# Attention row maxima: one mask addition and one maximum for both heads of a shared bank

## The chip, the cores and the metric

One core of one Trainium2 chip. The metric is device time in microseconds for one execution of the whole program. Smaller is better. Engines are named as in the profile: PE (TensorE matmuls), PEld (its weight loads), DVE (VectorE), ACT (ScalarE), POOL (GpSimd), SP (SyncE).

## The reference, cut to what matters

A transformer block on x of 4 batches x 1024 rows x 512 features: layer norm and modulation, attention with 16 heads of 32, a gated residual, then a second layer norm and a mixture-of-experts feed-forward. The change is in the attention:

```
scores = einsum('bsnh,btnh->bnst', k, q) / sqrt(32)
scores = triu(scores) + -10000.0 * tril(ones, k=-1)
attn   = softmax(scores, axis=2)
out    = einsum('bnkq,bknh->bqnh', attn, v)
```

The softmax needs, for each of 1024 rows and each head, the maximum of the scores that the triangular mask leaves.

## The kernel before, in words

The attention phase handles one batch after the other (a loop over three, and the fourth written out behind it). In a batch it computes the values (L701), then goes through eight pairs of heads. For each pair there are two passes over the scores.

**First pass, the maxima.** 128 rows of scores at a time (eight row tiles, qt 7 down to 0) come from PE into one of three ring banks of PSUM (`m_scores`, L727), up to 512 columns per bank. DVE reduces each bank to a row maximum (`m_reduce`, L511) and so sets the bank free (semaphore `m_red`). The list MUSES (L49) has 20 such banks for a pair, numbered 0 to 19. Where a row tile needs at most 256 columns in a bank, both heads share it: banks 10 (qt 5, 256 columns for each head), 13 (qt 4, 128), 18 (qt 1, 256) and 19 (qt 0, 128). All four hold the diagonal and must be masked; the mask tile is zero but for its last 128 columns. A masked maximum is one fused custom instruction per head that adds the mask, writes the sum back into the bank and keeps a running maximum (L519), and a second one that reads the maximum out (READ_ACCUMULATOR, recorded on the same line).

**Order.** PE, DVE, ACT and POOL each have their work written out by hand in one order. The maxima of pair p+1 are spread over the first nine of the twelve steps of pair p's second pass (M_DUE, L61). Step 8 brings banks 18 and 19. Then DVE turns the 20 maxima into a table S (`m_rows`, L527: five small operations, L531 to L540, each waiting for the one ahead of it), and PE transposes S in step 10 (`m_transpose`, L736; matmuls at L743) after waiting for `s_ready`. Because PE works in order, all that follows in step 10 and later stands behind that wait. ACT copies the transposed maxima into the operand stack (L397).

**Second pass.** Scores (L757), exponentials on ACT (L408), a triangle cut on POOL (L313), and the weighted sum of the values on PE (L777). In pairs 0, 2 and 4 DVE also makes the low parts of the next projections (L506; the projections on PE are L723, and they too take ring banks). In pairs 2, 4 and 6 DVE also takes reciprocals (L548), one behind each of eight maxima. The maxima of pair 0 are made among the values' matmuls, before the first second pass.

Of the kernel before, what the change touches and what calls it, by code (L numbers as in the profile page):

```python
# [4 lines left out]
P = 128  # L5
# [22 lines left out]
def attention_phase(nc, K):  # L28
# [7 lines left out]
    ALU, ACT, AX = mybir.AluOpType, mybir.ActivationFunctionType, mybir.AxisListType  # L36
    NPAIR = H // 2
# [3 lines left out]
    CH = 512  # L41
# [7 lines left out]
    MUSES = []  # L49
    for qt in reversed(range(NT)):  # L50
        first = min((qt + 1) * P, CH)
        rest = (qt + 1) * P - first
        for n, k0, part in ((first, 0, 0), (rest, CH, 1)):
# [4 lines left out]
            else:  # L58
                MUSES += [((e,), qt, k0, n, part) for e in range(2)]
    NM = len(MUSES)  # L60
    M_DUE = [min(NM, -(-NM * (s + 1) // M_STEPS)) for s in range(NST)]  # L61
    MT_AT = M_STEPS + 1
    P_AT = (0, 2, 4, 6)
# [5 lines left out]
    def first_maxima(quarter):  # L69

        done = lambda q: NM * min(max(q - M_FROM, 0), M_TO - M_FROM) // (M_TO - M_FROM)
        return range(done(quarter), done(quarter + 1))
# [3 lines left out]
    def take(kind, kept=None):  # L76

        z = next(z for z in longest_free if z != kept)
        longest_free.remove(z)
        longest_free.append(z)  # L80
        ring.append(kind)
        bank_at.append(z)
        return z
# [19 lines left out]
    for p in range(NPAIR - 1):  # L103
        for s in range(NST):
            for _ in range(M_DUE[s] - (M_DUE[s - 1] if s else 0)):
                take("m")
# [13 lines left out]
    with ctx:  # L120
        sb = lambda n, s, d=f32: ctx.enter_context(nc.sbuf_tensor(n, s, d))
        sem = lambda n: ctx.enter_context(nc.semaphore(n))
# [17 lines left out]
        mx = sb("mx", [P, 2, NT, 2])  # L140
# [47 lines left out]
        t_done, h_ready, hhi_ready, hlo_ready = sem("t_done"), sem("h_ready"), sem("hhi_ready"), sem("hlo_ready")  # L188
        v_done, v_ready = sem("v_done"), sem("v_ready")
        p_done, p_hi, p_lo = sem("p_done"), sem("p_hi"), sem("p_lo")  # L190
        m_done, m_red, mstep, s_ready = sem("m_done"), sem("m_red"), sem("mstep"), sem("s_ready")
        mt_done, mt_ready = sem("mt_done"), sem("mt_ready")
        sc_done, exp_done, pv_done, tri_done = sem("sc_done"), sem("exp_done"), sem("pv_done"), sem("tri_done")
# [7 lines left out]
        def bank_of(kind, n):  # L201
            return rb[bank_at[positions[kind][n]]]
# [6 lines left out]
        def stk_count(b, s, pairs):  # L209

            mine = lambda n: len(range(s, n, NSLOT))
            return b * (mine(NPAIR) * STACKED) + mine(pairs) * STACKED + PRIMED
# [264 lines left out]
        def _(dve):  # L477
# [23 lines left out]
            def p_low(b, hg, some):  # L501
                for n in some:
                    which, c = n // 2, n % 2
                    bank = bank_of("p", 4 * hg + n)
                    dve.wait_ge(p_hi, b * 16 + 4 * hg + n + 1)
                    nc.vector.scalar_tensor_tensor(st[:, 2 * which + 1, c * CH:(c + 1) * CH], bank[:, :],  # L506
                                                   K.bias[:, which * KC + hg:which * KC + hg + 1],
                                                   st[:, 2 * which, c * CH:(c + 1) * CH].bitcast(f32),
                                                   ALU.add, ALU.subtract).then_inc(p_lo, 1)

            def m_reduce(b, p, n):  # L511
                heads, qt, k0, w, part = MUSES[n]
                bank = bank_of("m", NM * p + n)
                dve.wait_ge(m_done, b * NPAIR * NM + p * NM + n + 1)
                if k0 <= qt * P < k0 + w:
                    apart(dve)
                    for x_, e in enumerate(heads):
                        o = bank[:, x_ * w:(x_ + 1) * w]
                        last = nc.vector.tensor_tensor_reduce(out=o, in0=o, in1=K.mask[:, CH - w:CH], scale=1.0, scalar=MASKED,  # L519
                                                              op0=ALU.add, op1=ALU.max, accum_out=mx[:, e, qt, part:part + 1])  # L520
                    last.then_inc(m_red, 1)
                else:
                    nc.vector.tensor_reduce(mx[:, heads[0]:heads[-1] + 1, qt, part],  # L523
                                            bank[:, 0:len(heads) * w].rearrange("p (e k) -> p e k", e=len(heads)),
                                            AX.X, ALU.max).then_inc(m_red, 1)

            def m_rows(b, p):  # L527

                base = b * NPAIR * 3 + p * 3
                dve.wait_ge(m_red, b * NPAIR * NM + (p + 1) * NM)  # L530
                nc.vector.tensor_tensor(mx[:, :, 4:NT, 0], mx[:, :, 4:NT, 0], mx[:, :, 4:NT, 1], ALU.max).then_inc(mstep, 1)  # L531
# [27 lines left out]
            def batch(b, more):  # L559
                p_low(b, 0, range(4))  # L560
                for n in range(NM):
                    m_reduce(b, 0, n)
                m_rows(b, 0)
                for p in range(NPAIR - 1):
                    n = r = 0
                    for s in range(NST):
                        while n < M_DUE[s]:
                            m_reduce(b, p + 1, n)
                            n += 1
                            if p % 2 == 0 and p >= 2 and s >= PV_LAG and r < 2 * RPC:  # L570
                                o_recip(b, p - 2 + r // RPC, [r % RPC])
                                r += 1
                        if p % 2 == 0 and p + 2 < NPAIR and s in P_AT:
                            p_low(b, (p + 2) // 2, [P_AT.index(s)])
                        if s == MT_AT:
                            m_rows(b, p + 1)
                if more:
                    layer_norm(b + 1)
                for n in (NPAIR - 2, NPAIR - 1):
                    o_recip(b, n, range(RPC))  # L580
                dve.wait_ge(mod2_in, b * 32 + 32)
                for j in range(NT):
                    bank = bank_of("w", j)
                    dve.wait_ge(w_done, b * NT + j + 1 + PRIMED)
                    dve.wait_ge(x1_out[j % 2], b * (NT // 2 * 16) + (j // 2) * 16 + PRIMED)
                    nc.vector.tensor_tensor(u[:, j % 2, :], bank[:, :], ga_bc[:, :], ALU.mult).then_inc(u_ready, 1)
                    if more:
                        split(b + 1, j)
# [81 lines left out]
        def _(pe):  # L670
# [56 lines left out]
            def m_scores(b, p, n):  # L727

                heads, qt, k0, w, part = MUSES[n]
                bank = bank_for(b, "m", NM * p + n)  # L730
                for x_, e in enumerate(heads):
                    last = nc.tensor.matmul(bank[:, x_ * w:(x_ + 1) * w], K.stk[0:96, p % NSLOT, 0, e, qt * P:(qt + 1) * P],  # L732
                                            K.stk[0:96, p % NSLOT, 1, e, k0:k0 + w], start=True, stop=True)
                last.then_inc(m_done, 1)
# [54 lines left out]
            def batch(b, more):  # L789
# [13 lines left out]
                for p in range(NPAIR):  # L803
                    n = 0
                    for s in range(NST):
                        scores(b, p, s)
                        if p + 1 < NPAIR:
                            if s == 0:
                                pe.wait_ge(stk_in[(p + 1) % NSLOT], stk_count(b, (p + 1) % NSLOT, p + 2))
                            while n < M_DUE[s]:  # L810
                                m_scores(b, p + 1, n)
# [56 lines left out]
def apart(eng):  # L868

    eng.nop(nofuse=True)  # L870
# [6 lines left out]
def program_a(nc, K, ctx):  # L877
    f32, f32r, bf16 = mybir.dt.float32, mybir.dt.float32r, mybir.dt.bfloat16
    sb = lambda n, s, d=f32: ctx.enter_context(nc.sbuf_tensor(n, s, d))
    K.ident = sb("ident", [P, P])  # L880
    K.expo = sb("expo", [P, 4])
    a = ExitStack()
    with a:
        sb = lambda n, s, d=f32: a.enter_context(nc.sbuf_tensor(n, s, d))
        K.whi = sb("whi", [P, KC, 3 * D], f32r)
        K.wlo = sb("wlo", [P, KC, 3 * D], f32r)
        K.wo = sb("wo_sb", [P, KC, D])
        K.bias = sb("bias", [P, 3 * KC])
        K.mask = sb("mask", [P, 512])
        K.V = sb("V", [P, NT * D + DH])  # L890
        K.S = sb("S", [P, NT, 64])
        with nc.sbuf_tensor("raw_lead", [P, 4 * S], f32):
            with nc.sbuf_tensor("wraw", [P, KC, 3 * D], f32) as K.wraw, nc.sbuf_tensor("wmod_c", [P, KC, D], f32) as K.wmod_c:
                pass
        K.stk = sb("stk", [P, NSLOT, 2, 2, S], f32r)
        attention_phase(nc, K)
# [7 lines left out]
CH = 512  # L904
# [1196 lines left out]
```

## Time and profile before

| what | us |
|---|---|
| median of three runs | 2076.98 (2072.25 to 2081.24) |
| the profiled execution | 2075.09 |
| its span, first to last instruction | 2073.3 |
| mean granted TensorE clock | 0.963 of full speed |

The attention phase fills about the first 1200 us of the span. A timeline row gives start, length, engine, line, operation, output<-input and, in brackets, the idle time of the engine ahead of it and who ended that idle time. A row with xN merges N instructions. A row of DVE can begin before the row ahead of it has ended.

### The profile page before, as it was taken

What the parts mean: (1) busy time and instruction counts of PE and PEld (TensorE: products, weight loads), DVE (VectorE), ACT (ScalarE), POOL (GpSimd) and SP (SyncE); (2) the same over time, 40 slices, a digit from 0 to 9 for tenths busy, and PEclk for the clock granted to TensorE, in tenths of its full rate; (3) what the DMA queues carried; (4) which work ended last, traced back from release to release, by engine and by line L of the source; (5) the groups of instructions that cost most, each with busy time, mean ns of one, the idle gap of its engine ahead of it and who ended that gap; (6) DMA issues with size and microseconds to landing.
All of it is one profiled execution on the core that took longest, in us unless ns stands there. A gap on an engine that the chain in (4) does not pass through costs nothing. (4 is left out here: it accounts for less than half of the span.)

```text
span 2073.3 us, 34791 instructions
## 1 busy us (share of the span) xinstructions
PE 1827.8 (88%) x9955; PEld 1164.0 (56%) x9956; DVE 1251.2 (60%) x3015; ACT 846.6 (41%) x1408; POOL 682.6 (33%) x770
## 2 busy tenths in 40 slices
PE   4999999999989999999999965999999959999980
PEld 1655535655436555446555424777777747888860
DVE  6456666456675566664566528555556746675577
ACT  4254563255553355552455613212222224545541
POOL 3011134011143011151011153445454579540076
PEclk8999999999999999999999986999999979999995
DMA  6222312322404222413222124222222377654399
GB/s 244 62 62 62 84 40 73 77 54 55 123 1 121 46 50 57 108 49 84 62 62 52 31 94 161 92 97 96 87 84 78 111 269 248 223 169 151 135 359 315
DMA packets 105978, 229.61 MB, mean 111 GB/s; under 512 B 22576, under 2 KB 22576, under 8 KB 105824
## 3 DMA queue, kind: packets, MB, share of 16 engines
q1 hardware_dynamic: 89824, 175.30, 28.5%
q0 software_dynamic: 14848, 50.34, 7.1%
q10 hardware_dynamic: 1152, 2.10, 0.3%
q8 instruction: 74, 1.21, 0.2%
q14 instruction: 80, 0.66, 0.1%
HBM read 111.22 MB, written 66.12 MB: 86 GB/s over the span
## 5 line engine op out<-in xcount | busy, mean ns | idle before, releaser
L408 ACT ACTIVATE pr<-sc 128x1024 f32<-128x1024 f32 (+3 forms) x384 | 307.9, 811 | 245.4 <-PE sc L757 242.6
L313 POOL TENSOR_SCALAR_AFFINE_SELECT pr<-pr 128x256 f32<-128x256 f32 x256 | 105.8, 413 | 888.0 <-ACT pr L408 887.8
L777 PE MATMUL O<-pr,V 128*32 128x512 f32 (+3 forms) x3072 | 327.0, 499 | 15.3 <-ACT oD L420 15.3
L519 DVE CUSTOM_DVE_ANT_0 ring<-ring,mask 128x512 f32<-128x512 f32 (+3 forms) x512 | 242.1, 510 | 70.9 <-PE ring L732 67.7
L523 DVE TENSOR_REDUCE mx<-ring 128x1 f32<-128x512 f32 x256 | 170.8, 679 | 165.8 <-PE ring L732 163.8
L757 PEld LDWEIGHTS sc<-stk 128*128 128x128 f32 x768 | 115.0, 188 | 239.1 <-ACT pr L408 140.2
L757 PE MATMUL sc<-stk 128*128 128x512 f32 (+3 forms) x768 | 240.4, 395 | 0.9 <-ACT stk L397 0.9
L732 PE MATMUL ring<-stk 96*128 96x512 f32 (+3 forms) x768 | 204.9, 355 | 17.9 <-DMA stk<-st 6.3
L732 PEld LDWEIGHTS ring<-stk 96*128 96x128 f32 x768 | 134.9, 189 | 63.4 <-DVE mx L519 14.4
L548 DVE RECIPROCAL oD<-oD 128x128 f32<-128x128 f32 x128 | 117.5, 934 | 29.9 <-ACT oD L420 29.9
L506 DVE SCALAR_TENSOR_TENSOR st<-ring,bias,st 128x512 fp32r<-128x512 f32 x64 | 48.1, 751 | 143.6 <-ACT st L382 143.1
L1863 PE MATMUL ue<-wup_e,xhi_e 128*128 x316 | 126.6, 423 | 3.7 <-DVE xlo_e L1805 3.7
L777 PEld LDWEIGHTS O<-pr,V 128*32 128x32 f32 x3072 | 61.0, 108 | 111.5 <-issue 75.0
L1965 POOL DMA_INDIRECT g_f<-ys,slots x64 | 71.5, 1118 | 150.5 <-POOLq L1675 131.3
L786 PE MATMUL ring<-wo_sb,oT 128*128 128x512 f32 x256 | 114.3, 593 | 6.2 <-POOL oT L320 6.2
L723 PE MATMUL ring<-hhi,whi 128*128 128x512 f32 x256 | 105.4, 412 | 11.9 <-DVE mx L523 11.0
L1246 ACT ACTIVATE relu<-up 128x512 f32<-128x512 f32 x56 | 33.5, 599 | 195.3 <-PE up L1576 195.3
L382 ACT ACTIVATE st<-ring,bias 128x512 fp32r<-128x512 f32 x64 | 44.1, 689 | 168.8 <-PE ring L723 168.8
L1805 DVE TENSOR_TENSOR xlo_e<-tx,xhi_e 128x512 fp32r<-128x512 f32 x79 | 54.5, 689 | 85.8 <-ACT xhi_e L1777 79.4
L1883 PE MATMUL de<-wdn_e,ahi_e 128*128 x316 | 106.1, 417 | 0.0
L723 PE MATMUL ring<-hhi,wlo 128*128 128x512 f32 x256 | 101.6, 397 | 0.0
L723 PE MATMUL ring<-hlo,whi 128*128 128x512 f32 x256 | 100.8, 394 | 0.0
(293 smaller groups left out, 3799.1 us busy)
## 6 DMA issues: line engine op xcount, KB each, us to landing
stk<-st SPq DMA_DIRECT2D x384, 128.0 KB, 2.4
x_e<-xs SPq DMA_DIRECT2D x79, 256.0 KB, 2.6
ys<-y_e SPq DMA_DIRECT2D x79, 256.0 KB, 2.1
xt<-in_L_attn_x_dram SPq DMA_DIRECT2D x16, 512.0 KB, 6.3
st<-in_L_attn_x_dram SPq DMA_DIRECT2D x32, 256.0 KB, 2.8
x1d<-pr SPq DMA_DIRECT2D x32, 256.0 KB, 2.1
raw_e<-in_L_ffn_w_up_dram POOLq DMA_DIRECT2D x16, 512.0 KB, 5.1
raw_e<-in_L_ffn_w_down_dram POOLq DMA_DIRECT2D x16, 512.0 KB, 6.0
```

The costliest lines, as they stand in the source:

```text
L313: nc.gpsimd.affine_select(out=t, in_=t, compare_op=ALU.is_ge, fill=0.0, base=0, pattern=[[0, 2], [1, P]], channel_multiplier=-1).then_inc( ...
L408: nc.scalar.activation(pr[:, g % PRB, :, off:], sc[g % 2][:, :, off:], ACT.Exp, scale=SCALE).then_inc(exp_done, 1)
L519: last = nc.vector.tensor_tensor_reduce(out=o, in0=o, in1=K.mask[:, CH - w:CH], scale=1.0, scalar=MASKED, op0=ALU.add, op1=ALU.max, accum_ ...
L523: nc.vector.tensor_reduce(mx[:, heads[0]:heads[-1] + 1, qt, part], bank[:, 0:len(heads) * w].rearrange("p (e k) -> p e k", e=len(heads)), ...
L548: last = nc.vector.reciprocal(t, t)
L723: last = nc.tensor.matmul(bank[:, :], w_[:, k, cols], x_(k), start=(t == 0), stop=(t == len(terms) - 1))
L732: last = nc.tensor.matmul(bank[:, x_ * w:(x_ + 1) * w], K.stk[0:96, p % NSLOT, 0, e, qt * P:(qt + 1) * P], K.stk[0:96, p % NSLOT, 1, e, k0 ...
L757: last = nc.tensor.matmul(sc[g % 2][:, e, off:], K.stk[:, p % NSLOT, 1, e, i * P:(i + 1) * P], K.stk[:, p % NSLOT, 0, e, c * CH + off:(c + ...
L777: last = nc.tensor.matmul(O[row:row + 32, off:], V[:, col:col + DH], pr[:, g % PRB, e, off:], start=(i == 0), stop=(i == 4 * c + 3))
L786: last = nc.tensor.matmul(bank[:, :], oT[:, k, t * P:(t + 1) * P], K.wo[:, k, :], start=(k == 0), stop=(k == KC - 1))
L1863: both = lambda: nc.tensor.matmul(ub[s % 2][:, :], xhi[:, s % 2, k, :], part(wup, at, 2 * EI, w), start=(k == 0), stop=(k == KC - 1), skip ...
L1883: last = nc.tensor.matmul(db[s % 2][:, :], a_[:, s % 2, k, :], part(wdn, (2 * k + h) * D, D, w_down), start=(n == 0), stop=(n == len(terms ...
```

## The change

In `m_reduce`, for the four banks of a pair that both heads share, one `tensor_tensor` adds the last 128 columns of the mask to the last 128 columns of each of the two heads (a broadcast of the mask over the heads, 256 columns in all, written back into the bank). It signals a new semaphore `m_masked`. DVE waits for that and then takes one `tensor_reduce` with the maximum over both heads (2 x w columns, two results). The instruction without work ahead of the fused form (`apart`) falls away in this branch. Banks with one head are handled as before.

```diff
+    SHARED = [n for n, (heads, qt, k0, w, part) in enumerate(MUSES) if len(heads) == 2 and k0 <= qt * P < k0 + w]
...
+        m_masked = sem("m_masked")
...
                 dve.wait_ge(m_done, b * NPAIR * NM + p * NM + n + 1)
-                if k0 <= qt * P < k0 + w:
+                if k0 <= qt * P < k0 + w and len(heads) == 2:
+                    both = bank[:, 0:2 * w].rearrange("p (e k) -> p e k", e=2)
+                    nc.vector.tensor_tensor(both[:, :, w - P:w], both[:, :, w - P:w],
+                                            K.mask[:, CH - P:CH].unsqueeze(1).broadcast_to([P, 2, P]), ALU.add).then_inc(m_masked, 1)
+                    dve.wait_ge(m_masked, b * (NPAIR * len(SHARED)) + p * len(SHARED) + SHARED.index(n) + 1)
+                    nc.vector.tensor_reduce(mx[:, 0:2, qt, part], both, AX.X, ALU.max).then_inc(m_red, 1)
+                elif k0 <= qt * P < k0 + w:
                     apart(dve)
                     for x_, e in enumerate(heads):
                         o = bank[:, x_ * w:(x_ + 1) * w]
```

## Rows read from the trace of the kernel before

**Rows 1.** The page, busy time (share of the span) and count of each engine.

```profile
PE 1827.8 (88%) x9955; PEld 1164.0 (56%) x9956; DVE 1251.2 (60%) x3015; ACT 846.6 (41%) x1408; POOL 682.6 (33%) x770
```

**Rows 2.** Windows, first batch: busy PE, PEld, DVE, ACT, POOL; clock; DMA share; GB/s.

```profile
80.00:345.00 265.00, 249.95 (x1488) 129.65 (x1488) 173.63 (x446) 134.08 (x203) 61.09 (x101) 1.00 0.25 64
```

**Rows 3.** Waits of PE: line <- releaser: us in total, times, longest us.

```profile
PE O L777 <- ACT oD L420: 15.3, 24, 1.4
PE ring L743 <- issue: 12.8, 28, 0.5
```

**Rows 4.** Timeline, PE, around the transposition of one pair.

```profile
424.86 0.51 PE L757 MATMUL sc<-stk 128*128 128x256 f32 x2
425.82 1.04 PE L743 MATMUL ring<-ident,S 128*64 128x128 f32 x8 [0.45 <-issue]
...
430.87 0.74 PE L757 MATMUL sc<-stk 128*128 128x512 f32 x2
...
433.81 1.06 PE L777 MATMUL O<-pr,V 128*32 128x512 f32 x8 [0.28 <-ACT oD L420]
```

**Rows 5.** Timeline, DVE, the same pair: banks 18 and 19 and the table.

```profile
423.43 0.43 DVE L519 CUSTOM_DVE_ANT_0 ring<-ring,mask 128x256 f32<-128x256 f32 x1 [0.71 <-PE ring L732]
...
424.16 0.14 DVE L519 DVE_READ_ACCUMULATOR2_ANT mx<- 128x1 f32 x1
424.16 0.33 DVE L519 CUSTOM_DVE_ANT_0 ring<-ring,mask 128x128 f32<-128x128 f32 x1
...
424.66 0.14 DVE L519 DVE_READ_ACCUMULATOR2_ANT mx<- 128x1 f32 x1
424.84 0.17 DVE L531 TENSOR_TENSOR mx<-mx 128x8 f32<-128x8 f32 x1
...
425.54 0.18 DVE L540 TENSOR_TENSOR S<-negm,mhi 128x16 f32<-128x16 f32 x1
```

**Rows 6.** Lines by form, DVE: busy us, mean ns | idle before <-releasers.

```profile
L523 DVE TENSOR_REDUCE mx<-ring 128x1 f32<-128x512 f32 x256 | 170.8, 679 | 165.8 <-PE ring L732 163.8
...
L519 DVE CUSTOM_DVE_ANT_0 ring<-ring,mask 128x256 f32<-128x256 f32 x128 | 51.7, 445 | 21.4 <-PE ring L732 21.4
...
L506 DVE SCALAR_TENSOR_TENSOR st<-ring,bias,st 128x512 fp32r<-128x512 f32 x64 | 48.1, 751 | 143.6 <-ACT st L382 143.1
...
L519 DVE CUSTOM_DVE_ANT_0 ring<-ring,mask 128x128 f32<-128x128 f32 x128 | 35.6, 320 | 2.6 <-PE ring L732 2.6
L1809 DVE TENSOR_TENSOR h_e<-ue,cross_e 128x256 f32<-128x256 f32 x79 | 33.5, 424 | 36.4 <-ACT cross_e L1781 36.4
```

**Rows 7.** Timeline, DVE: a maximum and the independent instruction behind it.

```profile
409.38 0.69 DVE L523 TENSOR_REDUCE mx<-ring 128x1 f32<-128x512 f32 x1 [0.85 <-PE ring L732]
409.99 0.42 DVE L519 CUSTOM_DVE_ANT_0 ring<-ring,mask 128x256 f32<-128x256 f32 x1
```

**Rows 8.** Timeline, ACT, behind the transposition of rows 4.

```profile
429.57 1.30 ACT L408 ACTIVATE pr<-sc 128x256 f32<-128x256 f32 x2
431.65 1.02 ACT L408 ACTIVATE pr<-sc 128x1024 f32<-128x1024 f32 x1 [0.78 <-PE sc L757]
```

**Rows 9.** Timeline, PE, pair 2 of the second batch, step 6.

```profile
473.82 0.63 PE L732 MATMUL ring<-stk 96*128 96x512 f32 x2
474.52 0.50 PE L723 MATMUL ring<-hhi,whi 128*128 128x512 f32 x1
```

**Rows 10.** Timeline, DVE, the same step: bank 13.

```profile
473.89 0.27 DVE L519 CUSTOM_DVE_ANT_0 ring<-ring,mask 128x128 f32<-128x128 f32 x1
...
474.33 0.14 DVE L519 DVE_READ_ACCUMULATOR2_ANT mx<- 128x1 f32 x1
```

**Rows 11.** Timeline, PE, first batch: among the values, pair 6, pair 7.

```profile
86.90 1.03 PE L732 MATMUL ring<-stk 96*128 96x512 f32 x2
...
282.83 0.44 PE L732 MATMUL ring<-stk 96*128 96x128 f32 x2 [0.74 <-DVE mx L519]
...
299.50 1.06 PE L777 MATMUL O<-pr,V 128*32 128x512 f32 x8 [1.18 <-ACT oD L420]
```

## The prediction

> **What bounds the kernel now.** I read the page first. PE is busy for 88% of the span, DVE for 60% [rows 1]. Then the windows, because an average over phases says little. In the first batch's attention PE works 249.95 us of 265, DVE 173.63, and the clock is at full speed [rows 2]. So PE sets the pace there and DVE has a third of its time free. A saving of DVE time alone would change nothing, and a loss of DVE time is free, except where PE stands waiting for DVE. The next view is therefore PE's waits. Two are regular. The transposition of the maxima waits 28 times, 12.8 us in all, so 0.46 us each [rows 3]: seven pairs in each of four batches. The view calls the releaser "issue", but the timelines name it. PE's last scores end at 425.37, and the transposition starts at 425.82 after 0.45 us of nothing [rows 4]. On DVE the last operation on the table ends at 425.72 [rows 5]. So PE waits for DVE's chain from banks 18 and 19 through the table, and those two banks are among the four that the change touches. Here DVE is the bound of a PE-bound stage.
>
> **What the four edits cost on DVE.** The row lengths mislead. By length a masked maximum of 256 columns is 445 ns plus 140 ns for its read-out, and one of 128 is 320 plus 140 [rows 5, 6]. But the read-out and the next maximum both start at 424.16 [rows 5]: the read-out overlaps what follows. I therefore count from start to start. Bank 18 (two heads of 256) takes 424.16 - 423.43 = 0.73 us. Bank 19 (two of 128) takes 424.66 - 424.16 = 0.50. The read-out's end at 424.80 and a gap of 0.04 bring the table to its start at 424.84: the chain is 1.41 us long.
>
> The new chain, operation by operation. The addition works on 256 columns, half read from and written to a ring bank, the mask from SBUF. The nearest row is L1809, also a `tensor_tensor` of 256 columns with one PSUM input: 0.42 us [rows 6]. The wait for its own result I take as 0.04, like the gap between the last read-out and L531 [rows 5]. The maximum over 2 x 256 columns has the size of L523, 0.68 us [rows 6]. What follows without depending on it starts 409.99 - 409.38 = 0.61 after its start [rows 7]. The maximum over 2 x 128 I take as 0.42: L519 loses 445 - 320 = 125 ns for 128 columns [rows 6], hence some 0.25 for 256, and 0.68 - 0.25 = 0.43. The chain becomes 0.42 + 0.04 + 0.61 for bank 18, 0.42 + 0.04 + 0.42 for bank 19 and 0.04 to the table: 1.99 us. That is **0.58 us longer**, although it has half as many rows. The reason is in the columns: the fused form passes 768 columns through DVE, the new one 256 + 512 + 256 + 256 = 1280, and it must wait twice for itself.
>
> The bounds. If dependent operations overlapped as independent ones do, a row of 512 would cost 0.61 and one of 256 0.36, and the chain would be 0.36 + 0.61 + 0.36 + 0.36 = 1.69: 0.28 longer. I see no way to zero or a gain, since this leaves the columns alone. From above, the addition could be as slow as L506, which takes 0.75 for 512 columns [rows 6], hence 0.50 for 256, and the maxima over two heads slower by the same 0.08; with waits of 0.08 the chain is 0.58 + 4 x 0.08 + 2 x 0.04 = 0.98 longer. I take 0.58, since L1809 is the same operation at the same size.
>
> The Trainium skill (VectorE: DVE Perf Modes, "The DRAIN you can't avoid") has the next operation begin only when the pipe is empty, and its table of rules advises a smaller number of operations. By that, row lengths would add up: 2 x 585 = 1170 ns against 424 + 679 = 1103 for bank 18, and 2 x 460 = 920 against about 850 for bank 19, so that the chain would become 0.14 us shorter. The trace disagrees where it can be seen, with the two starts at 424.16 [rows 5]; it is one of the rivals below.
>
> **What the other engines make of it.** The transposition starts later by the whole 0.58, since PE is already waiting there, and everything behind it on PE moves. Does some later wait swallow it? ACT is the candidate: 24 times PE waits for ACT's copy of the output [rows 3], for example 0.28 us at 433.81 [rows 4]. But ACT's exponential ahead of that copy has itself waited 0.78 us for the scores that PE began at 430.87 [rows 4, 8]. So ACT follows PE here, and the delay passes through. ACT's earlier exponentials, at 429.57, run back to back [rows 8]; they hide none of it on PE. In pairs 0 to 5 I count the full 0.58: 6 x 0.58 = 3.48 us a batch. Behind pair 6's transposition PE waits 1.18 us for ACT [rows 11], as pair 7 has no maxima to make and ACT falls behind; there I count half, 0.3, between 0 and 0.58. Pair 0's own transposition, among the values, shows no wait (28 waits for 32), and I take its cover as enough; without cover it is 0.58 a batch more.
>
> **Banks 10 and 13** set PE back in three places. In pairs 2 and 4 a projection needs bank 13's place. PE's work ahead of it ends at 474.45, and it starts at 474.52, right behind the read-out's end at 474.47 [rows 9, 10]. There is no slack: bank 13 takes 474.47 - 473.89 = 0.58 until it is free, and 0.42 + 0.04 + 0.42 = 0.88 after the change, so 0.30 each, 0.60 a batch. In pair 6 PE waits 0.74 us for bank 10 [rows 11], with DVE in arrears because of the reciprocals: the start-to-start cost rises from 0.73 to 1.07, so 0.34 a batch. Among the values two maxima's matmuls take 1.03 us together [rows 11]: the second waits for bank 10, which comes free after 0.42 + 0.04 + 0.68 = 1.14 instead of 424.30 - 423.43 = 0.87 (bank 18 as its pattern, rows 5), so 0.27 a batch. In the odd pairs I found no wait for these banks, and with neither projections nor reciprocals DVE is idle before banks 18 and 19, so I count nothing; were that cover missing, three pairs would lose 0.34 each. The instruction without work that falls away is worth nothing that the rows show. No DMA, no queue of SP or POOL and no ACT instruction moves by itself. Behind DVE's new wait stand only its own next maxima, counted above.
>
> **The sum.** A batch loses 3.48 + 0.3 + 0.60 + 0.34 + 0.27 = 4.99 us, four batches 20.0. The profiled execution took 2075.09 us, 1.8 more than its span. That gives 2095.1, and on the median of the runs, 1.9 above it, **2097 us**, 1.0% slower. With the chain's bounds (0.28 and 0.98 in place of 0.58) the loss scales to 20.0 x 0.48 = 9.7 and 20.0 x 1.69 = 34 us: 2087 to 2111.
>
> **The rivals.** *Not slower: ACT swallows the delay.* If the exponentials behind each transposition were bound by ACT's own order (copies of the maxima, then three exponentials), the 24 delays would land in the wait for ACT's output copy. It decides from the point where ACT is never idle between the transposition and that copy. The 1.18 us of pair 7 speak for it, the 0.78 us of ACT's idle time against [rows 8, 11]. Only the banks' 1.21 us a batch would be left: 2077 + 4.8 = 2082 us, no change that can be told. *DVE becomes the bound.* Each pair gets 2 x 0.34 for banks 10 and 18 and 2 x 0.30 for 13 and 19, 1.28 us, over 32 pairs 41 us of DVE time; if PE paid all of it, 2118. Against it stands a third of idle time on DVE [rows 2]. *The change doesn't lengthen the chain.* If the rows' lengths told the real cost, the chain would be 0.14 shorter and 24 waits shorter with it: 2077 - 3.4 = 2073.6 us. This is the result that the skill's rule on the drain would give.
>
> **How the numbers follow.** The forecast has 0.74, ACT swallowing it 0.16, DVE as the bound 0.06, the shorter chain 0.04. About 0.5% (10.4 us) is what a measurement of this kernel can tell from no change. The forecast's low end lies just at that, so 0.03 of it counts as "same". Slower: 0.71 + 0.06 = 0.77. Same: 0.03 + 0.16 + 0.03 = 0.22. Faster: 0.01. For 8 in 10 the range takes the forecast's bounds, less the far part of the upper one, and some of the first rival: 2083 to 2109.
>
> **What would show it.** In the changed kernel's profile, L743 should still be waited for 28 times, at about 1.04 us each (29 us in all) and not 0.46. DVE's time from the start of bank 18 to L531 should be near 1.99 us. The addition should show about 0.42 us and the maxima 0.68 and 0.42. The projection of rows 9 should show a wait of about 0.3 us, and pair 6 one of 1.1. If L743's wait grows and the total doesn't, the delay went into another wait, and PE's wait for L420 must have shrunk. The prediction is wrong if operations that wait for each other overlap, if the addition is far from L1809, or if PE's stall moves without cost.

## The result and the profile after

The changed kernel takes 2099.16 us (median of four runs, 2093.53 to 2100.81), the kernel before 2076.52 us beside it. The ratio is 1.0106, with a 95% interval of 1.0085 to 1.0127: slower by 17.7 to 26.4 us. The forecast was 2097 us. The profiled execution of the changed kernel is the shortest of its four: 2093.53 us, with a span of 2091.8. Its lines stand some eight numbers higher: the addition is L519, the maximum over both heads L522, the fused form L527, the table L539 to L548, the transposition L751.

The page's busy times, as in [rows 1]: PE's is the same, DVE's is 27.5 us longer, with 256 instructions fewer.

```profile
PE 1826.6 (87%) x9955; PEld 1163.0 (56%) x9956; DVE 1278.7 (61%) x2759; ACT 849.0 (41%) x1408; POOL 680.1 (33%) x770
```

PE's waits by line, as in [rows 3]. The transposition still waits 28 times, now 28.8 us instead of 12.8; the wait for ACT's output copy is what it was.

```profile
PE ring L751 <- issue: 28.8, 28, 1.2
PE O L785 <- ACT oD L422: 15.3, 24, 1.4
```

DVE's timeline for the pair of [rows 5]. From bank 18's start to the table's there are 430.80 - 428.81 = 1.99 us, before 1.41.

```profile
428.81 0.43 DVE L519 TENSOR_TENSOR ring<-ring,mask 128x256 f32<-128x256 f32 x1 [0.60 <-PE ring L740]
429.27 0.69 DVE L522 TENSOR_REDUCE mx<-ring 128x2 f32<-128x512 f32 x1
429.88 0.42 DVE L519 TENSOR_TENSOR ring<-ring,mask 128x256 f32<-128x256 f32 x1
430.34 0.43 DVE L522 TENSOR_REDUCE mx<-ring 128x2 f32<-128x256 f32 x1
430.80 0.17 DVE L539 TENSOR_TENSOR mx<-mx 128x8 f32<-128x8 f32 x1
431.00 0.17 DVE L541 TENSOR_SCALAR negm<-mx 128x16 f32<-128x16 f32 x1
431.21 0.26 DVE L544 CAST mhi<-negm 128x16 fp32r<-128x16 f32 x1
...
431.59 0.18 DVE L548 TENSOR_TENSOR S<-negm,mhi 128x16 f32<-128x16 f32 x1
```

PE's timeline for the same pair, as in [rows 4]: bank 18's matmuls, the transposition, and the wait for ACT's copy, which is still 0.28.

```profile
428.37 0.57 PE L740 MATMUL ring<-stk 96*128 96x256 f32 x4
...
431.87 1.04 PE L751 MATMUL ring<-ident,S 128*64 128x128 f32 x8 [1.02 <-issue]
...
439.87 1.06 PE L785 MATMUL O<-pr,V 128*32 128x512 f32 x8 [0.28 <-ACT oD L422]
```

PE's timeline in the first batch, where the prediction counted waits for banks ([rows 9, 11]): the first maximum's matmul, bank 10 among the values, a values matmul that waits for a maximum, the first transposition, bank 13 in pair 2, then three waits in pair 6, its transposition, and pair 7.

```profile
77.83 0.50 PE L740 MATMUL ring<-stk 96*128 96x512 f32 x1 [1.46 <-DMA stk<-st]
...
87.50 0.50 PE L740 MATMUL ring<-stk 96*128 96x512 f32 x1 [0.32 <-DVE mx L522]
...
94.39 0.50 PE L717 MATMUL ring<-whi,hhi 128*128 128x512 f32 x1 [0.17 <-DVE mx L522]
...
96.59 0.60 PE L751 MATMUL ring<-ident,S 128*64 128x128 f32 x4
...
180.04 0.50 PE L731 MATMUL ring<-hhi,whi 128*128 128x512 f32 x1 [0.36 <-DVE mx L522]
...
287.40 0.44 PE L740 MATMUL ring<-stk 96*128 96x128 f32 x2 [1.02 <-DVE mx L522]
290.20 0.49 PE L740 MATMUL ring<-stk 96*128 96x512 f32 x1 [0.70 <-DVE mx L531]
292.50 0.44 PE L740 MATMUL ring<-stk 96*128 96x384 f32 x1 [0.22 <-DVE mx L527]
297.73 0.49 PE L751 MATMUL ring<-ident,S 128*64 128x128 f32 x3 [1.02 <-issue]
305.00 1.06 PE L785 MATMUL O<-pr,V 128*32 128x512 f32 x8 [1.18 <-ACT oD L422]
```

The first maximum's matmul and the same two transpositions in the kernel before:

```profile
77.97 0.50 PE L732 MATMUL ring<-stk 96*128 96x512 f32 x1 [1.52 <-DMA stk<-st]
...
96.36 0.82 PE L743 MATMUL ring<-ident,S 128*64 128x128 f32 x6
...
292.23 1.03 PE L743 MATMUL ring<-ident,S 128*64 128x128 f32 x8 [0.45 <-issue]
```

From the first to the last transposition, a batch's **stretch** was 292.23 - 96.36 = 195.87 us and is now 297.73 - 96.59 = 201.14. That is 5.27 us in the first batch, and 5.24 to 5.35 in the other three. Ahead of it, from a batch's first maximum to its first transposition, 96.36 - 77.97 = 18.39 us became 96.59 - 77.83 = 18.76: 0.37 more, and 0.37 to 0.39 in the other batches. Four batches make 21.1 + 1.5 = 22.6 us, as much as the medians differ.

The work of the other phases didn't change, but their time varies. In all four stretches of these two kernels the granted clock is 1.00. Between two batches it is 0.98 once in each kernel, and behind the last transposition 0.93; from there to the end the profiled executions of all kernels below took 889 to 898 us. I use the stretch for the experiments too, since single executions of one kernel lie up to 11 us apart (2070.24 to 2081.25 for the kernel before), while the stretch of these two repeats to 0.3 us from batch to batch. A median and four stretches can differ by some microseconds.

### The profile page after: what moved, and what is told of

It reads as the page before. It is cut to its first block and busy times, and to the rows that moved or that the text cites. A ratio compares the mean times of both kernels' runs of the same rounds, so it can differ in the third digit from the quotient of the medians.

```text
span 2091.8 us, 34500 instructions
## 1 busy us (share of the span) xinstructions
PE 1826.6 (87%) x9955; PEld 1163.0 (56%) x9956; DVE 1278.7 (61%) x2759; ACT 849.0 (41%) x1408; POOL 680.1 (33%) x770
## 5 line engine op out<-in xcount | busy, mean ns | idle before, releaser
L785 PE MATMUL O<-pr,V 128*32 128x512 f32 (+3 forms) x3072 | 325.7, 498 | 15.3 <-ACT oD L422 15.3
L527 DVE CUSTOM_DVE_ANT_0 ring<-ring,mask 128x512 f32<-128x512 f32 (+1 forms) x256 | 157.8, 637 | 41.9 <-PE ring L740 38.3
```

The lines of the kernel that those rows point to most:

```text
L785: last = nc.tensor.matmul(O[row:row + 32, off:], V[:, col:col + DH], pr[:, g % PRB, e, off:], start=(i == 0), stop=(i == 4 * c + 3))
```

## The experiments

The theory: PE waits for DVE's chain of banks 18 and 19 and the table; the chain is some 0.57 us longer, and PE pays that whole; banks 10 and 13 cost the rest. Rival A: DVE's added time counts wherever it lies. Rival B: ACT swallows the delay. Rival C: the merged maximum is what costs, not the addition and its wait. Medians of the kernel before: 2075.39 us beside the first four, 2077.41 beside the next four, 2077.92 beside the last three.

| kernel | median us | ratio to before, 95% | transposition's waits, us | stretch of the first batch, us |
|---|---|---|---|---|
| before | 2076.52 | 1 | 12.8 | 195.87 |
| changed | 2099.16 | 1.0106 (1.0085 to 1.0127) | 28.8 | 201.14 |
| e1_tail_only | 2089.34 | 1.0065 (1.0051 to 1.0078) | 29.3 | 200.15 |
| e2_head_only | 2086.11 | 1.0047 (1.0032 to 1.0062) | 15.2 | 198.13 |
| e3_after_early | 2106.76 | 1.0142 (1.0124 to 1.0160) | none | 201.49 |
| e4_before_early | 2091.89 | 1.0071 (1.0058 to 1.0085) | none | 200.11 |
| e5_no_add | 2066.63 | 0.9953 (0.9937 to 0.9968) | none | 194.35 |
| e6_adds_first | 2089.48 | 1.0063 (1.0047 to 1.0079) | 22.7 | 199.63 |
| e10_before_one_last | 2074.64 | 0.9991 (0.9980 to 1.0003) | none | 195.68 |
| e11_after_one_last | 2081.83 | 1.0024 (1.0014 to 1.0034) | 9.5 | 197.12 |
| e7_one_more | 2084.25 | 1.0036 (1.0019 to 1.0052) | 23.3 | 198.71 |
| e14_after_nop | 2102.97 | 1.0128 (1.0108 to 1.0147) | 34.4 | 202.62 |
| e8_no_mask | 2063.05 | 0.9927 (0.9911 to 0.9942) | 0.5 | 193.65 |

### One half of the change alone: e1_tail_only, e2_head_only

```diff
-                if k0 <= qt * P < k0 + w and len(heads) == 2:
+                if k0 <= qt * P < k0 + w and len(heads) == 2 and n >= 18:    # e1
+                if k0 <= qt * P < k0 + w and len(heads) == 2 and n < 18:     # e2
```

> The change in banks 18 and 19 alone, the two that stand directly ahead of the table; banks 10 and 13 as before. Theory (PE waits for the end of DVE's chain, and the chain is 0.57 us longer): the transposition (before L743) waits 28 times at 1.03 us instead of 0.46, so 28 x 0.57 = 16 us slower than before, some 2093 us. Rival A (what counts is DVE's added time wherever it lies; banks 10 and 13 add as much as 18 and 19): half of the whole loss, some 11 us. Rival B (ACT swallows the delay behind the transposition): the wait grows and the total does not.

> The change in banks 10 and 13 alone, 18 and 19 as before. Theory: the transposition waits 0.46 us as before; only the bank waits grow (0.3 in pairs 2 and 4 each, 0.3 to 0.5 in pair 6, 0.3 among the values), so 5 to 6 us slower than before, some 2082 us. Rival A: some 11 us slower.

PE's waits in e1_tail_only: the transposition waits as in the changed kernel.

```profile
PE ring L751 <- issue: 29.3, 28, 1.2
```

And in e2_head_only: the transposition, then bank 10 in pair 6 and among the values, then bank 13 in pairs 2 and 4.

```profile
PE ring L751 <- issue: 15.2, 28, 0.8
PE ring L740 <- DVE mx L522: 5.4, 8, 1.0
PE ring L731 <- DVE mx L522: 2.9, 8, 0.4
```

The tail alone costs 13.9 us (10.6 to 16.2 by the interval), the head alone 10.7 (6.6 to 12.9). The tail carries the wait at the transposition, as expected; its stretch, 4.28 us longer, says 17 us for four batches. The head costs about twice the 5 to 6 us that I expected. Its stretch is 2.26 longer: some 0.6 from pairs 2 and 4, 0.78 from pair 6, and 0.6 from the transposition, whose waits grew by 2.4 us although its banks were untouched (see the last section). By totals alone rival A, 11 us for each, is not excluded by this pair of runs.

### More time ahead of the transposition: e3_after_early, e4_before_early

```diff
-M_STEPS = 9
+M_STEPS = 8
...
-    MT_AT = M_STEPS + 1
+    MT_AT = M_STEPS + 2
```

> The changed kernel with the maxima spread over eight steps instead of nine, the transposition still in step 10: the chain gets one step more, about 1.65 us, before PE asks for its result. Theory: the wait of 1.03 us is covered and all 28 vanish, so 28.8 us faster than the changed kernel, some 2070 us, if the denser maxima bring no new waits for banks; against the early form of the kernel before only the 5 us of banks 10 and 13 are left. Rival A: the 20 us between the two forms stay, since DVE does the same work.

> The kernel before with the same shift (eight steps, transposition in step 10). Theory: its 28 waits of 0.46 us vanish: 12.8 us faster than before, some 2064 us, if the denser maxima bring no new waits for banks. Rival B (a wait of PE there costs nothing, since ACT is late behind it): no change.

Both expectations of the total failed: the waits at the transposition are gone, and both kernels are slower than before. The denser maxima collide with other work, in the pairs with projections and in pair 6. PE's waits in e4_before_early:

```profile
PE O L777 <- ACT oD L420: 22.8, 38, 1.4
PE ring L723 <- DVE mx L519: 18.6, 24, 1.1
```

The second row is new: projections now wait for masked maxima. The odd pairs, which have no projections, still tell the forms apart cleanly. By PE's timelines, from the start of the transposition made in pair 0 to that made in pair 1 there are 151.93 - 129.65 = 22.28 us before and 153.38 - 130.47 = 22.91 changed; with the earlier maxima 153.93 - 131.95 = 21.98 in e4 and 153.55 - 131.53 = 22.02 in e3. Where the chain has cover, the change costs 0.04 us in such a pair, and not 0.63. That speaks for the theory and against rival A. The gap of 14.9 us between the two totals is not all work. At the full granted clock of 1.00 the stretches of e3 and e4 differ by 201.49 - 200.11 = 1.38 us, 5.5 in four batches, which is the 5 us expected for banks 10 and 13. The second and the fourth stretch of e3 ran at a granted clock of 0.99 and 0.98 and took 203.05 and 204.30 us, while e4's four took 199.75 to 200.21 at 1.00. The rest of the gap lies outside the stretches and stays open.

### Only bank 19 last: e10_before_one_last, e11_after_one_last

The cleaner form of the same question: one bank moves by one step.

```diff
+    M_DUE[M_STEPS - 2] = NM - 1
     MT_AT = M_STEPS + 1
```

> The kernel before with bank 18 made one step earlier, so that only bank 19 is made in step 8; nothing else moves. Theory: behind bank 19's scores stand 0.50 us of maxima instead of 1.23, so the chain ends 0.73 us earlier and the 0.46 us of all 28 waits vanish: 8 to 13 us faster than before, 2064 to 2069 us, as ACT may take back up to 0.2 us of each in its wait ahead of the next pair. Rival B (PE's wait there is free): no change.

> The changed kernel with the same shift of bank 18. Theory: behind bank 19's scores stand 0.42 + 0.04 + 0.42 us, the chain ends within the cover, and the transposition no longer waits; against the shifted form of the kernel before only banks 10 and 13 cost anything, 5 to 10 us. Rival A (DVE's added time counts wherever it lies): the shifted forms differ by the same 22 us as the unshifted.

The shifted forms differ by 2081.83 - 2074.64 = 7.2 us, the unshifted by 22.6. So some 15 us of the change are the lost cover at the transposition; the 7 that stay are the banks and what is left of that wait. Rival A, which wanted the same 22, falls. In the shifted changed kernel the transposition still waits 9.5 us, where I had expected none. PE's matmuls of bank 19 in pair 0, then DVE:

```profile
128.06 0.34 PE L741 MATMUL ring<-stk 96*128 96x128 f32 x2
```

```profile
128.54 0.42 DVE L520 TENSOR_TENSOR ring<-ring,mask 128x256 f32<-128x256 f32 x1
...
129.46 0.38 DVE L540 TENSOR_TENSOR mx<-mx 128x8 f32<-128x8 f32 x1
```

DVE comes to bank 19 a little late, 0.48 us after its matmuls began (0.56 in pair 1), against 0.44 for bank 18 in the changed kernel, since step 7 now has three banks. More comes from the table's first operation, which takes 0.38 us here (0.29 in pair 1) and 0.17 in the kernel before (see the last section).

The other expectation failed in a way that taught more. In e10 all 28 waits of 0.46 us are gone, 12.8 us, and the time is only 2.8 us lower (ratio 0.9991; the interval includes 1). PE's waits, and PE's timeline right behind the transposition made in pair 0:

```profile
PE O L778 <- ACT oD L421: 24.4, 52, 1.4
```

```profile
131.48 1.07 PE L778 MATMUL O<-pr,V 128*32 128x512 f32 x8 [0.28 <-ACT oD L421]
```

The wait for ACT's output copy stood 24 times for 15.3 us; now it stands 52 times for 24.4, so 9.1 of the 12.8 us have moved there. Behind the transposition PE needs that copy next, and it comes 0.28 us later than PE would like. Rival B is thus right for the wait that was there: a large part of the 0.46 us was hidden by ACT anyway. It is wrong for what the change adds: from the transposition of [rows 4] to the next wait for ACT's copy there are 433.81 - 425.82 = 7.99 us before and 439.87 - 431.87 = 8.00 changed, so nothing is swallowed in between.

### What the chain is made of: e5_no_add, e6_adds_first, e8_no_mask

e5 drops the addition and the wait for it, e6 orders the four operations of banks 18 and 19 as addition, addition, maximum, maximum, and e8 is the kernel before with a plain maximum for every masked one.

```diff
-                    nc.vector.tensor_tensor(both[:, :, w - P:w], both[:, :, w - P:w],    # e5
-                                            K.mask[:, CH - P:CH].unsqueeze(1).broadcast_to([P, 2, P]), ALU.add).then_inc(m_masked, 1)
-                    dve.wait_ge(m_masked, b * (NPAIR * len(SHARED)) + p * len(SHARED) + SHARED.index(n) + 1)
...
+            def last_two(b, p):                                # e6
+                for steps in ((0,), (1,)):
+                    for n in (NM - 2, NM - 1):
+                        m_reduce(b, p, n, steps)
...
-                if k0 <= qt * P < k0 + w:                      # e8, on the kernel before
+                if False:
```

> The changed kernel without the addition and its wait: the four shared banks of a pair get one maximum over both heads, with the mask left out of it (the masked scores count in those maxima; the exponentials are cut to the triangle as always). Theory: the chain from bank 18 to the table is 0.61 + 0.42 + 0.04 = 1.07 us, against 1.41 before and 1.99 changed; the transposition's wait falls to 0.12 us, 28 x 0.34 = 9.5 us faster than before, some 2065 us. Rival C (the cost of the change is the merged maximum over two heads and not the addition with its wait): still slower than before.

> The changed kernel with both additions of banks 18 and 19 ahead of their two maxima, so that each wait for an own result is covered by other work; the same operations on the same columns. Theory (columns and waits both count): the chain is 0.35 + 0.35 + 0.61 + 0.42 + 0.04 = 1.77 us instead of 1.99, the transposition waits 0.82 us instead of 1.03, so 6 us faster than the changed kernel, some 2093 us, still slower than before. If the own waits were the whole cost, it would fall to the 1.41 us of before, and 16 us would come back.

> The kernel before with the mask left out of all sixteen masked maxima of a pair; each becomes a plain maximum, over both heads in the shared banks (the masked scores count in them; the exponentials are cut to the triangle as always). Theory: the chain is as without the addition, 1.07 us; the single-head banks win some 0.04 us each, which frees banks a little earlier: 11 to 14 us faster than before, some 2064 us. Rival A (DVE's time counts wherever it lies): 12 single maxima more at 0.04 to 0.14 us in 32 pairs, 15 to 50 us on top.

DVE in e6_adds_first, the chain of one pair: 428.54 - 426.82 = 1.72 us (1.77 expected).

```profile
426.82 0.76 DVE L521 TENSOR_TENSOR ring<-ring,mask 128x256 f32<-128x256 f32 x2 [0.60 <-PE ring L753]
427.49 1.01 DVE L525 TENSOR_REDUCE mx<-ring 128x2 f32<-128x512 f32 x2
428.54 0.17 DVE L547 TENSOR_TENSOR mx<-mx 128x8 f32<-128x8 f32 x1
```

DVE in e5_no_add: 422.25 - 421.19 = 1.06 us (1.07 expected).

```profile
421.19 1.02 DVE L519 TENSOR_REDUCE mx<-ring 128x2 f32<-128x512 f32 x2 [0.59 <-PE ring L737]
422.25 0.28 DVE L536 TENSOR_TENSOR mx<-mx 128x8 f32<-128x8 f32 x1
```

So of the chain's 1.99 us, 0.27 go to the two operations waiting for their own results, and 1.72 - 1.06 = 0.66 to the additions as such. With waits covered it is still longer than the fused form's 1.41, so the columns count. e6 came 9.7 us below the changed kernel by the medians, where 6 were expected; by the four stretches it is 6.4. Its transposition waits fit (22.7 us, 0.81 each, 0.82 expected). Rival C falls: the merged maximum alone is **faster** than the kernel before, by 10.8 us in e5 (6.6 to 13.1; by the four stretches, 6.9). PE's waits there no longer list the transposition, and the wait for ACT's copy grew to 18.4 us:

```profile
PE O L782 <- ACT oD L422: 18.4, 36, 1.4
```

e8 beats both kernels, by 14.9 us against the kernel before. By the medians it adds only some 4 us to e5, although eight more maxima of each pair (the expectation miscounted them as twelve) lost their mask and read-out; the 15 to 50 us on top that rival A wanted are not there. Both leave the mask out of the maxima: the value that is subtracted ahead of the exponential is then at least the true maximum, and it cancels in the softmax. It needs scores whose masked part isn't far above the rest.

### A delay by itself: e7_one_more

```diff
                 dve.wait_ge(mstep, base + 3)
+                nc.vector.tensor_copy(mhi[:, :, :], negm[:, :, :]).then_inc(mstep, 1)
+                dve.wait_ge(mstep, base + 4)
```

> The kernel before with one more operation in the table's chain (the rounding of negm to mhi is done a second time, with a wait for it; same result). It touches no bank and no mask. Theory (any delay of the chain beyond the 0.46 us passes to PE whole): 0.175 + 0.035 = 0.21 us more in each of 28 waits, 5.9 us slower than before, some 2082 us. Rival B (part of it is swallowed by ACT's late copy of the output): less than 3 us.

PE's waits, and the lines by form of the operation behind the added one:

```profile
PE ring L745 <- issue: 23.3, 28, 1.0
```

```profile
L541 DVE COPY S<-mhi 128x16 f32<-128x16 f32 x32 | 9.5, 297 | 1.1
```

6.3 us slower (3.9 to 10.8), where 5.9 were expected; that they agree is in part luck. The waits grew by 10.5 us and not by 5.9: 0.375 each, of which 0.21 are the added operation; most of the rest is the operation behind it, which takes 297 ns here and 183 in the kernel before. The four stretches grew by 10.5 us too, more than the median shows; behind the last transposition the profiled execution took 889 us, that of the kernel before 895. A pure delay of this chain, with no bank and no mask touched, goes into PE's time.

### The instruction without work: e14_after_nop

```diff
                 if k0 <= qt * P < k0 + w and len(heads) == 2:
+                    apart(dve)
```

> The changed kernel with the instruction without work that stands ahead of the fused form put back ahead of the addition. In the kernel before, bank 18's first maximum starts 0.54 us after its matmuls began, in the changed one 0.44. If that instruction is the cause, this start moves back by 0.10 and the transposition waits some 1.12 us instead of 1.03: 2.8 us slower than the changed kernel, some 2102 us. If it costs nothing (as the prediction had it), the start stays at 0.44 and the time as changed.

DVE's timeline in e14_after_nop. Bank 18's matmuls began at 431.78 there, so the addition starts 0.51 after them: 0.07 later than in the changed kernel, not 0.10.

```profile
432.29 0.43 DVE L520 TENSOR_TENSOR ring<-ring,mask 128x256 f32<-128x256 f32 x1 [0.67 <-PE ring L741]
...
434.28 0.17 DVE L540 TENSOR_TENSOR mx<-mx 128x8 f32<-128x8 f32 x1
434.48 0.40 DVE L542 TENSOR_SCALAR negm<-mx 128x16 f32<-128x16 f32 x1
```

The chain is again 1.99 us. The transposition's waits rose by 5.6 us, 0.20 each: 0.07 from the later start, and most of the rest from the table, where now L542 takes 0.40 us instead of 0.17. The time is 3.8 us above the changed kernel's, but the two were run beside different runs of the kernel before, and the intervals overlap.

## Why the prediction came out, point by point

**What bounds the stage: right.** PE's 28 waits stayed 28 and grew to 28.8 us; 29 were forecast. The odd pairs of e3 and e4 show that the change is nearly free where the chain has cover; e11 shows it in part.

**The chain: right, 1.99 us forecast and measured.** The addition took 0.423 us on average (0.42 from L1809), the maxima 0.693 and 0.426 (0.68 and 0.42), and the gap of a wait for an own result was 0.03 to 0.04. Start-to-start counting was what made it right. The rows of the fused form and its read-out add up to 2.09 us and took 1.41, since they overlap. The new rows add up to 1.97 and took 1.99, since nearly each waits for the one ahead of it. The rival by which row lengths add up, with a shorter chain, fell. It rested on half of what the Trainium skill (VectorE: DVE Perf Modes, "The DRAIN you can't avoid") says: the same paragraph adds, "A next op that is not held starts earlier". The trace agrees with that addition, since a read-out and the next maximum both start at 424.16 [rows 5].

**The instruction without work: wrong.** "Worth nothing that the rows show": bank 18's first operation starts 0.54 us after its matmuls begin in the kernel before and 428.81 - 428.37 = 0.44 in the changed one. e14 gave back 0.07 of that. That it didn't hurt the sum, and that 28.8 us of waits came so close to 29, is luck: a second thing that I hadn't foreseen, L544 at 0.26 us instead of 0.17, took about as much.

**The passage through PE: right for pairs 0 to 5, wrong for pair 6.** "There I count half": nothing was swallowed. From pair 6's transposition to the waiting matmul there are 299.50 - 292.23 = 7.27 us before and 305.00 - 297.73 = 7.27 after. ACT's timeline of the changed kernel shows why. The last two exponentials ahead of the output copy wait for PE there:

```profile
301.61 1.03 ACT L410 ACTIVATE pr<-sc 128x1024 f32<-128x1024 f32 x1 [0.32 <-PE sc L765]
302.84 1.02 ACT L410 ACTIVATE pr<-sc 128x1024 f32<-128x1024 f32 x1 [0.21 <-PE sc L765]
```

The last of them in the kernel before:

```profile
297.35 1.02 ACT L408 ACTIVATE pr<-sc 128x1024 f32<-128x1024 f32 x1
```

It starts 297.35 - 292.23 = 5.12 us after the transposition before and 302.84 - 297.73 = 5.11 changed, each time 0.04 behind the end of its scores on PE (297.31 and 302.80). I had read the 1.18 us as ACT being in arrears from before the transposition. ACT had next to no idle time there before, but its last exponential follows PE in both kernels. The term of 0.3 should have been 0.57, 0.27 us a batch more. The argument for pairs 0 to 5 held, but its wording was too wide: a wait can be worth less than its length. The first part of the old 0.46 us was free (e10); only what lies beyond ACT's copy is paid whole.

**Banks 10 and 13: right in pairs 2 and 4, oversized among the values, undersized in pair 6.** The projection waits 0.36 us (0.30 on top of a gap of 0.07 forecast). Among the values bank 10 costs 0.18 (0.27 forecast): in e2 the way from the first maximum to the transposition takes 18.57 us against 18.39. In pair 6 I counted bank 10 alone, 0.34. The three waits there grew by 0.28 + 0.05 + 0.22 = 0.55; my reading, which no run separates, is that DVE is behind all through that pair and bank 13's extra time adds to bank 10's.

**Pair 0's cover among the values: wrong.** "I take its cover as enough": the transposition there waits for nothing, but a values matmul ahead of it now waits 0.17 us for a maximum of the last banks (94.39). In e1, which changes only banks 18 and 19, the way from the first maximum to the transposition takes 18.58 us against 18.39, so 0.19 a batch where the prediction had nothing.

**The sum.** Forecast 4.99 us a batch, measured 5.27 + 0.37 = 5.64. Pair 6's passage (0.27), its banks (0.21) and the values (0.19 - 0.09 = 0.10) make up 0.58 of the 0.65 between them. Of the rivals, ACT swallowing the delay and DVE as the bound of everything both fell, the former with the exception that e10 shows.

## What to carry to other kernels

Before replacing fused operations by fewer plain ones, count the columns that pass through the engine and the waits for own results, and price both forms from start to start in a timeline, not by row lengths: here half as many rows made a chain 0.58 us longer. An engine with a third of its time idle can still be the bound at one hand-over, and a delay there is paid as often as the hand-over occurs. Removing a wait and lengthening it aren't worth the same per microsecond; look for what would be late next on either side.

## What I had not expected of the hardware

In nearly every variant one of the table's five small operations takes longer than in the kernel before, though none of the five was changed: L544 in the changed kernel, L536 in e5_no_add, L540 in e11_after_one_last, L541 in e7_one_more, L542 in e14_after_nop. The lines by form of e14_after_nop and of the changed kernel:

```profile
L542 DVE TENSOR_SCALAR negm<-mx 128x16 f32<-128x16 f32 x32 | 11.9, 371 | 1.1
```

```profile
L544 DVE CAST mhi<-negm 128x16 fp32r<-128x16 f32 x32 | 8.1, 252 | 1.1
```

Both take 175 ns in the kernel before. The added 0.08 to 0.2 us sit in the chain that PE waits for, so over 28 transpositions they are 2 to 6 us by themselves, by my estimate. In e2 some pairs show a gap of 0.29 us at the same place and a copy of 0.28 (L547); its larger transposition waits go with these. The operation that suffers is another one wherever the program ahead of it has another length. That suggests where the instruction lies, but no run tested it, and the cause stays open.
